# Grouped cross attention: another order of the dense pieces, key rows copied out by ScalarE, context split in one step

## The chip, the cores and the metric

One core of a Trainium2 chip. The metric is the device time of one execution in microseconds (us), as the median of several runs. All six sublayers run in one launch; the change touches the fifth, from about 2360 to 3330 us of the span.

## What is computed

A two-layer decoder with post-layernorm on x of shape (8, 256, 512); every sublayer adds its result to x and normalises. The fifth sublayer is the grouped cross attention, for which x is (8, 256, 512) and the context (8, 256, 512):

```python
q = (hidden_states @ Wq).reshape(B, S, 16, 128)
k = (encoder_hidden_states @ Wk).reshape(B, S_enc, 4, 128)
v = (encoder_hidden_states @ Wv).reshape(B, S_enc, 4, 128)
q = rms_norm(q, q_norm_w); k = rms_norm(k, k_norm_w)
k = jnp.repeat(k, 4, axis=2); v = jnp.repeat(v, 4, axis=2)
probs = softmax(einsum('bqhd,bkhd->bhqk', q, k) * 128 ** -0.5)
out = einsum('bhqk,bkhd->bqhd', probs, v).reshape(B, S, 2048) @ Wo
x = layernorm(x + out)
```

## The kernel before

**Units and steps.** `cross_attention_grouped` takes one sequence and half of the heads at a time: 8 sequences times 2 halves are 16 units, 8 heads (2 groups of 4) each. A unit's *period* is 8 steps, `n` = 0 to 7, one for each head. `grouped_schedule` (L1740) writes down the order of the work in a step, and all engines walk through that same list, each doing its own share of every item, in order. Every engine is an in-order queue, so an item that waits holds back all that stands behind it on that engine.

**Items.** Fixed in each step: `S` (scores of head n), `T` (transposes of the probabilities of head n-3, four 128x128) and `O` (probabilities times values of head n-4); heads below zero are those of the unit before. Between them stand the *pieces*: `k`, `v` (key and value rows from the context, 24 matmuls of 256 columns each), `q0_0`, `q0_1`, `q1_0`, `q1_1` (query rows of group 0 or 1, 12 matmuls of 512 columns), `yA0`, `yA1`, `yB0`, `yB1` (output projection of the previous unit, first and second half of its heads, 12 matmuls of 512 columns), and short groups of transposes: `xT0`, `xT1` (x of the next unit), `qT0_0` to `qT1_1` (query rows), `kT0`, `kT1` (key rows). The `dense` pieces are k, v, the q's and the y's. Every product is three matmuls on a high part and a rest of each operand (`split_matmul`, L105).

**Banks.** There are 8 PSUM banks. Scores use 2 and 3, T uses 4 and 5, O uses 6 and 7, and all pieces share banks 0 and 1 (`grouped_uses`). A piece is put into its bank only when the use of that bank before it is *freed* (`wait_bank`): by ScalarE's copy for a q (after the square, L2059, L2063), by VectorE's subtraction of the high part for the transposes and v (`rest`, L98, after ScalarE's `high`, L93), by VectorE's own product for kT (L2257, after ScalarE's L2117), by VectorE's addition into z for a y (L2187), and, for k, by VectorE's scaling of the key rows at the end of step 4 (L2263).

**What a head's scores do.** VectorE takes the row maxima from the bank (L2166) and scales them (L2171); ScalarE then takes two exponentials (L2070). As `S` stands first in a step, what ScalarE and VectorE do for the items of that step stands behind this.

**GpSimd.** It normalises the probabilities (L2007), takes inverse roots (L1996, `root`) and splits the next unit's context, two of its four chunks in step 1 and two in step 2 (`split_context`, L88 and L98).

**Waits of TensorE that the change touches.** S0 of a unit waits for `qT0_0` of the period before, S2 for `qT0_1`, S4 for `qT1_0`, S6 for `qT1_1`. The weights of the second half of the heads are rounded and subtracted during unit 7 and after (`SPLITS_AT`), by ScalarE and VectorE at the ends of steps.

**In order, with the bank in brackets, a period of the kernel before is:**

```
0: S  qT0_1[0] v[1]      T  kT1[0]           O
1: S  q1_0[1]            T  yA0[0]           O
2: S  q1_1[1]            T  xT0[0] yA1[1]    O
3: S  qT1_0[0] xT1[1]    T  k[0]             O
4: S  yB0[1]             T  qT1_1[1]         O   (VectorE: key rows scaled)
5: S  q0_0[0]            T  yB1[1]           O
6: S  q0_1[0]            T  kT0[1]           O
7: S  qT0_0[1]           T                   O
```

Of the kernel before, what the change touches and what calls it, by code (L numbers as in the profile page):

```python
# [15 lines left out]
ALU = mybir.AluOpType  # L16
# [3 lines left out]
P = 128  # L20
B = 8
T = 256
D = 512
KC = D // P
# [1683 lines left out]
HD = 128  # L1708
# [33 lines left out]
def grouped_schedule(prev, own, following):  # L1742

    steps = []
    for n in range(HH):
        step = []  # L1750
        if own:
            step.append(("S", "own", n))
        early = {0: [("qT0_1", "own"), ("v", "own")], 1: [("q1_0", "own")], 2: [("q1_1", "own")], 3: [("qT1_0", "own"), ("xT1", "next")],
                 4: [("yB0", "prev")], 5: [("q0_0", "next")], 6: [("q0_1", "next")], 7: [("qT0_0", "next")]}
        late = {0: [("kT1", "own")], 1: [("yA0", "prev")], 2: [("xT0", "next"), ("yA1", "prev")], 3: [("k", "next")],
                4: [("qT1_1", "own")], 5: [("yB1", "prev")], 6: [("kT0", "next")], 7: []}
        step += [(what, whose, None) for what, whose in early[n]]
        step.append(("T", "own", n - T_LAG) if n >= T_LAG else ("T", "prev", n + HH - T_LAG))
        step += [(what, whose, None) for what, whose in late[n]]
        step.append(("O", "own", n - O_LAG) if n >= O_LAG else ("O", "prev", n + HH - O_LAG))  # L1760
        there = {"prev": prev, "own": own, "next": following}
        steps.append([item for item in step if there[item[1]]])
    return steps


def grouped_uses(u, prev, own, following):

    banks = {"qT0_1": 0, "v": 1, "kT1": 0, "q1_0": 1, "yA0": 0, "q1_1": 1, "xT0": 0, "yA1": 1, "qT1_0": 0, "xT1": 1, "k": 0,  # L1770
             "yB0": 1, "qT1_1": 1, "q0_0": 0, "yB1": 1, "q0_1": 0, "kT0": 1, "qT0_0": 1}
    rings = {"S": 2, "T": 4, "O": 6}
    of = {"prev": 1 - u, "own": u, "next": 1 - u}
    out = []
    for step in grouped_schedule(prev, own, following):
        for what, whose, h in step:
            if h is None:
                out.append((f"{what}.{of[whose]}", banks[what]))
            else:
                out.append((f"{what}{h}.{of[whose]}", rings[what] + h % 2))  # L1780
    return out


def cross_attention_grouped(core, name, x_src, ctxT_src, x_dst, half_way, weights):
# [42 lines left out]
    with ExitStack() as ctx:  # L1827
# [162 lines left out]
        @block.gpsimd  # L1990
        def _(pool):

            def root(nth, part):
                cols = slice(0, 4 if part == 0 else 8)
                pool.wait_ge(mean_ready, nth)
                pool.tensor_tensor(rroot[:, part, cols], mean_squares[:, part, cols], core.minus_half[:, cols], ALU.pow).then_inc(rroot_ready, 1)  # L1996

            def split_context(w, c):

                high_part(pool, ctx_parts[0][:, c, :], context[:, c, :]).then_inc(context_rounded, 1)  # L2000
                pool.wait_ge(context_rounded, w * KC + (c + 1))
                subtract(pool, ctx_parts[1][:, c, :], context[:, c, :], ctx_parts[0][:, c, :]).then_inc(context_split, 1)

            def normalise(w, s):

                pool.wait_ge(inverse_ready, w * HH + (s + 1))
                pool.tensor_tensor(probs[:, s % 4], probs[:, s % 4], inverse[:, s, :].unsqueeze(2).broadcast_to([P, TT, S1]), ALU.mult)\  # L2007
                    .then_inc(normalised, 1)

            def period(x_now, prev, own, following):  # L2010
                w = x_now.w
                for n in range(HH):
                    if n == 1 and following:
                        pool.wait_ge(context_loaded, (w + 2) * 16)
                        if own:
                            pool.wait_ge(v_split, w + 1)
                    if n == 7 and following:
                        root(w * 3 + 5, 1)
                    if n == 0 and prev:
                        normalise(w - 1, HH - 1)  # L2020
                    if n > 0 and own:
                        normalise(w, n - 1)
                    if 0 < n < 3 and following:
                        split_context(w + 1, 2 * n - 2)
                        split_context(w + 1, 2 * n - 1)
                    if n == 3 and own:
                        root(w * 3 + 3, 2)
                    if n == 4 and following:
                        root(w * 3 + 4, 0)
                    if n == 6 and prev and (x_now.half == 1 and not (isinstance(w, int) and w == B)):  # L2030
                        pool.wait_ge(moved, x_now.b * STEPS)
                        pool.tensor_tensor(rstd[:, :], vareps[:, :], core.minus_half[:, 0:TT], ALU.pow).then_inc(rstd_ready, 1)

            every_unit(pool, period)

        @block.scalar
        def _(act):
# [9 lines left out]
            def period(x_now, prev, own, following):  # L2047
# [6 lines left out]
                def square(what, of, nth):  # L2054

                    wait_full(what, of)
                    if not (isinstance(nth, int) and nth < 2):
                        act.wait_ge(summed, nth - 1)
                    act.activation(squares[:, slot_of[what], :], psum[bank_of(x_now, what, of)][:, :], ACT.Square).then_inc(squared, 1)  # L2059
# [18 lines left out]
                for n, step in enumerate(grouped_schedule(prev, own, following)):  # L2078
                    for what, whose, h in step:
# [14 lines left out]
                            high_part_act(act, ctxT[0][:, h, :], psum[bank_of(x_now, f"O{h}", of)][:, 0:T]).then_inc(ctx_rounded, 1)  # L2094
                        elif what == "k":
                            square(what, of, of_w * 5)
                        elif what in ("q0_0", "q0_1", "q1_0", "q1_1"):
                            if what == "q0_0" and isinstance(of_w, int) and of_w == 0:
                                act.wait_ge(gain_ready, 2)
                            q_out(what, of, of_w * 5 + (1 + 2 * int(what[1]) + int(what[3])))  # L2100
                        elif what in ("qT0_0", "qT0_1", "qT1_0", "qT1_1"):
                            g, j = int(what[2]), int(what[4])
                            wait_full(what, of)
                            high_part_act(act, qT[0][:, g, 2 * j:2 * j + 2, :],
                                          psum[bank_of(x_now, what, of)][:, :].rearrange("p (h t) -> p h t", h=2)).then_inc(qT_rounded, 1)
                        elif what in ("xT0", "xT1"):
                            j = int(what[2])
                            wait_full(what, of)
                            high_part_act(act, xT[0][:, 2 * j:2 * j + 2, :],
                                          psum[bank_of(x_now, what, of)][:, :].rearrange("p (c t) -> p c t", c=2)).then_inc(xT_rounded, 1)  # L2110
                        elif what == "v":
                            wait_full(what, of)
                            high_part_act(act, v[0][:, of], psum[bank_of(x_now, what, of)][:, :].rearrange("p (t n) -> p t n", t=TT))\
                                .then_inc(v_rounded, 1)
                        elif what in ("kT0", "kT1"):
                            wait_full(what, of)
                            act.activation(kT[0][:, int(what[2]), :].bitcast(F32R), psum[bank_of(x_now, what, of)][:, 0:S1], ACT.Copy,  # L2117
                                           scale=gain[:, 0:1]).then_inc(kT_rounded, 1)
# [7 lines left out]
        def _(dve):  # L2126
# [19 lines left out]
            def period(x_now, prev, own, following):  # L2146
# [66 lines left out]
                for n, step in enumerate(grouped_schedule(prev, own, following)):  # L2213
                    for what, whose, h in step:
# [44 lines left out]
                        elif what in ("yA0", "yA1", "yB0", "yB1"):  # L2259
                            add_rows(what, of)  # L2260
                    if n == 4 and following:
                        dve.wait_ge(rroot_ready, (w + 1) * 3 + 1)
                        dve.tensor_tensor(k_rows[:, :, :].rearrange("p t (g d) -> p (t g) d", g=GH),  # L2263
                                          psum_of("k", 1 - u)[:, :].rearrange("p (a d) -> p a d", a=4),
                                          rroot[:, 0, 0:4].unsqueeze(2).broadcast_to([P, 4, HD]), ALU.mult).then_inc(free_of("k", 1 - u), 1)
                        wait_free("k", 1 - u)
                        dve.sem_inc(k_scaled, 1)
                    if own:
                        use = f"S{n}.{u}"
                        dve.wait_ge(free[x_now.bank(use)], x_now.count(use) + 2)  # L2270
# [9 lines left out]
        def _(pe):  # L2280

            def period(x_now, prev, own, following):
# [17 lines left out]
                for n, step in enumerate(grouped_schedule(prev, own, following)):  # L2300
                    for what, whose, h in step:
# [8 lines left out]
                        if what == "S":  # L2310
                            g = h // HG
                            if h == 0:
                                wait_free_in_last("qT0_0", u)
                            elif h % 2 == 0:
                                wait_free(f"qT{g}_{h % HG // 2}", u)
                            for t in range(TT):
                                ins = split_matmul(pe, out[:, t * S1:(t + 1) * S1], [part[:, g, h % HG, t * P:(t + 1) * P] for part in qT],
                                                   [part[:, g, :] for part in kT], start=True, stop=True)
# [620 lines left out]
```

## Time and profile before

| | us |
|---|---|
| median of 3 runs | 3930.24 |
| lowest and highest run | 3929.76, 3943.0 |
| the profiled execution | 3938.4 |
| its span, first to last instruction | 3936.6 |
| busy in the span: PE, DVE, ACT, POOL | 3200.7, 1837.3, 1257.3, 455.1 |
| mean granted TensorE clock | 0.924 of full speed |

PE is TensorE, DVE VectorE, ACT ScalarE, POOL GpSimd. PE's instructions overlap: one that shows 0.39 us may be followed 0.23 us after its start. The number in brackets at a row of a timeline is the idle time of the engine before it, with the instruction that ended it. In a row of the windows the granted clock is the column behind POOL.

### The profile page before, as it was taken

Reading aid. Unit: us, or ns where it says so; the run is one execution under the profiler, and the core shown is the slowest. Engines: PE = TensorE matmul, PEld = TensorE weight load, DVE = VectorE, ACT = ScalarE, POOL = GpSimd, SP = SyncE. Lnnn points to the kernel's source line nnn. Section 1 sums busy time; section 2 is a strip of 40 time slices with the busy share of each in tenths; the row PEclk is TensorE's granted clock in tenths of the full one; section 3 lists DMA queues with packets and bytes.
Section 4 is the critical chain, followed back from the end, with each engine's and each line's share of the span. In section 5 each row is a group of like instructions: output and inputs, shape, how many; then the busy total and the mean of one; then the engine's idle time right before and its main releaser. Section 6 shows DMA issues by size and latency. Waiting matters only on the chain. (4 is left out here: it accounts for less than half of the span.)

```text
span 3936.6 us, 48753 instructions
## 1 busy us (share of the span) xinstructions
PE 3200.7 (81%) x16434; PEld 2085.7 (53%) x16467; DVE 1837.3 (47%) x3379; ACT 1257.3 (32%) x3204; POOL 455.1 (12%) x469
## 2 busy tenths in 40 slices
PE   6999567778786599999788876888888887799894
PEld 5666312222221567877555545777777776444442
DVE  5666556666664212112166654555555555211113
ACT  2333234445444111111144434444444443111110
POOL 1000100000000200000100003232233232400002
PEclk9999879998987799999899988999999998899997
DMA  1000264444440300000100002111110100700323
GB/s 65 22 16 17 61 88 74 70 69 69 69 70 22 108 13 21 12 11 17 40 19 25 21 24 79 44 38 38 59 63 30 38 32 29 271 28 32 112 75 119
DMA packets 128286, 207.68 MB, mean 53 GB/s; under 512 B 9720, under 2 KB 60376, under 8 KB 128128
## 3 DMA queue, kind: packets, MB, share of 16 engines
q1 hardware_dynamic: 111424, 166.86, 16.6%
q0 software_dynamic: 7664, 27.40, 2.0%
q10 hardware_dynamic: 9040, 11.33, 0.9%
q8 instruction: 97, 1.59, 0.2%
q14 instruction: 61, 0.50, 0.0%
HBM read 146.87 MB, written 58.29 MB: 52 GB/s over the span
## 5 line engine op out<-in xcount | busy, mean ns | idle before, releaser
L1148 DVE TENSOR_REDUCE x_minus_max<-banks 128x2 f32<-128x1024 f32 x256 | 308.8, 1221 | 183.1 <-PE banks L1256 180.4
L1093 ACT ACTIVATE x_probs<-banks 128x512 f32<-128x512 f32 x512 | 290.8, 596 | 288.0 <-PE banks L1274 215.4
L1274 PE MATMUL banks<-x_stacked_q,x_stacked_k 105*128 105x512 bf16 x512 | 211.7, 425 | 77.3 <-ACT x_probs L1093 54.6
L481 ACT ACTIVATE a_probs<-banks,a_minus_max 128x128 f32<-128x128 f32 (+1 forms) x512 | 208.6, 425 | 145.3 <-DVE a_minus_max L564 143.6
L1256 PE MATMUL banks<-x_stacked_k,x_stacked_q 102*128 102x512 bf16 x512 | 176.1, 430 | 91.2 <-DMA x_stacked_k<-x_mask_parts_dram 65.7
L2070 ACT ACTIVATE x_probs<-banks,x_minus_max,x_rroot 128x256 f32<-128x256 f32 x256 | 142.1, 559 | 285.5 <-DVE x_minus_max L2171 285.5
L1274 PEld LDWEIGHTS banks<-x_stacked_q,x_stacked_k 105*128 105x128 bf16 x512 | 51.1, 101 | 302.4 <-ACT x_probs L1093 186.4
L2007 POOL TENSOR_TENSOR x_probs<-x_probs,x_inverse 128x512 f32<-128x512 f32 x128 | 141.5, 1105 | 595.7 <-DVE x_inverse L2271 595.7
L2718 DVE TENSOR_TENSOR m_h<-banks,m_silu 128x512 f32<-128x512 f32 x39 | 27.0, 692 | 318.1 <-PE banks L2834 164.5
L564 DVE TENSOR_REDUCE a_minus_max<-banks 128x2 f32<-128x512 f32 (+1 forms) x192 | 131.8, 687 | 82.3 <-remote 55.1
L1593 DVE TENSOR_TENSOR f_hT<-banks,f_silu 128x256 f32<-128x256 f32 (+1 forms) x88 | 37.3, 424 | 280.4 <-ACT f_silu L1519 280.4
L1285 PE MATMUL banks<-x_probs,x_v 128*32 128x512 f32 x1024 | 158.5, 695 | 6.9 <-ACT x_probs L1093 6.9
L1693 PE MATMUL banks<-f_w_down,f_hT 128*128 128x512 f32 (+1 forms) x352 | 154.0, 593 | 0.0
L2829 PE MATMUL banks<-m_w,m_xT 128*128 (+1 forms) x312 | 145.6, 611 | 3.2 <-issue 3.2
L2139 DVE TENSOR_REDUCE x_square_sums<-x_squares 128x4 f32<-128x512 f32 x80 | 54.9, 686 | 196.7 <-ACT x_squares L2059 196.7
L717 PE MATMUL banks<-a_k_of_head,a_qT 128*128 128x512 f32 x256 | 141.9, 640 | 1.8 <-issue 1.3
L105 PE MATMUL banks<-f_x_high,f_w_gate 128*128 128x256 f32 (+1 forms) x352 | 113.1, 321 | 36.9 <-DVE f_x_rest L98 36.9
L2815 PE MATMUL banks<-m_w,m_hT 128*128 (+1 forms) x312 | 140.4, 592 | 0.8 <-ACT m_hT L2617 0.8
L2834 PE MATMUL banks<-m_w,m_xT 128*128 (+1 forms) x312 | 140.3, 592 | 0.0
L105 PE MATMUL banks<-x_w_kv_high,x_context_high 128*128 128x256 f32 x256 | 91.7, 358 | 51.2 <-DVE x_qT_rest L98 41.2
L578 DVE COPY a_probsT<-banks 128x512 f32<-128x512 f32 x192 | 129.8, 683 | 4.5 <-PE banks L727 3.8
L727 PEld LDWEIGHTS banks<-ident,a_probs 128*128 128x128 f32 x768 | 90.8, 143 | 69.7 <-issue 52.2
(376 smaller groups left out, 7920.2 us busy)
## 6 DMA issues: line engine op xcount, KB each, us to landing
x_x<-x_after SPq DMA_DIRECT2D x24, 512.0 KB, 4.3
x_parts_dram<-x_parts SPq DMA_DIRECT2D x16, 768.0 KB, 8.9
x_stacked_q<-x_parts_dram SPq DMA_DIRECT2D x48, 256.0 KB
x_stacked_k<-x_parts_dram SPq DMA_DIRECT2D x48, 256.0 KB
x_after<-a_z SPq DMA_DIRECT2D x16, 512.0 KB, 2.8
x_after<-x_z SPq DMA_DIRECT2D x16, 512.0 KB, 2.8
x_context<-in_ctxT SPq DMA_DIRECT2D x16, 512.0 KB, 5.1
m_w<-in_m_g SPq DMA_DIRECT2D x8, 1024.0 KB, 5.4
```

Of the source, the lines that this page charges most:

```text
L105: ins = pe.matmul(out, stationary[a].bitcast(F32R), moving[b].bitcast(F32R), start=start and k == 0, stop=stop and k == len(pairs) - 1, ** ...
L481: ins = act.activation(probs[:, n % 3, i * width:(i + 1) * width], psum[uses.bank(use)][:, i * width:(i + 1) * width], ACT.Exp, bias=minus ...
L717: pe.matmul(bank[:, :], qT[:, c, P:T], k_of_head[:, h:h + 2, :], start=True, stop=False)
L1093: act.activation(probs[:, n % 8, :], psum[at.bank(f"exp{n}")], ACT.Exp, scale=SCALE)\
L1148: dve.tensor_reduce(minus_max[:, c % 2, h % 4, 2 * (n % 2):2 * (n % 2) + 2], at.pair(use), AX.X, ALU.max, negate=True)\
L1256: ins = pe.matmul(at.pair(use)[:, k, :], stacked[0][to][0:MAX_ROW, h, t * P:(t + 1) * P], stacked[1][to][0:MAX_ROW, h, :], start=True, sto ...
L1274: ins = pe.matmul(psum[at.bank(use)], stacked[1][u][:, h, s * P:(s + 1) * P], stacked[0][u][:, h, :], start=True, stop=True)
L1285: ins = pe.matmul(psum[6][32 * i:32 * i + 32, :], v[:, u, s, 4 * c + i, :], probs[:, (4 * n + i) % 8, :], start=s == 0, stop=s == PT - 1)
L1693: pe.matmul(psum[uses.bank(use)][:, :], hT[0:m, j, t * P:(t + 1) * P], w_down[0:m, j, :], start=j == 0, stop=False, skip_group_check=True)
L2007: pool.tensor_tensor(probs[:, s % 4], probs[:, s % 4], inverse[:, s, :].unsqueeze(2).broadcast_to([P, TT, S1]), ALU.mult)\
L2070: ins = act.activation(probs[:, s % 4, t, :], bank[:, t * S1:(t + 1) * S1], ACT.Exp, bias=minus_max[:, s, t:t + 1], scale=rroot[:, 1 + s / ...
L2829: ins = pe.matmul(psum[GATE + u], xT[:, u, c, :], weight(buffer, 0, c), start=c == 0, stop=c == KC - 1)
```

## The change

Three things. The items between S, T and O get another order and, with it, other banks, which now alternate strictly. ScalarE copies k out of its bank behind its square, which frees the bank, and VectorE scales the copied rows in place, at the same point as before (end of step 4). GpSimd splits all four chunks of the context in step 1; the root for group 1 is taken in step 2 instead of 3, that for group 0 of the next unit in step 6 instead of 7, and that for the layernorm in step 7 instead of 6. TensorE's waits of S are written out anew: S0 waits for kT0 and qT0_0 of the period before, S2 for qT0_1, S4 for qT1_0, S6 for qT1_1. A period is now:

```
0: S  v[0]               T  q1_0[1]              O
1: S  yA0[0]             T  q1_1[1]              O
2: S  xT0[0] kT1[1]      T  qT1_0[0] yA1[1]      O
3: S  xT1[0] qT1_1[1]    T  k[0]                 O
4: S  q0_0[1]            T  yB0[0]               O   (VectorE: key rows scaled)
5: S  q0_1[1]            T                       O
6: S  kT0[0]             T  qT0_0[1] yB1[0]      O
7: S  qT0_1[1]           T                       O
```

```diff
-        early = {0: [("qT0_1", "own"), ("v", "own")], 1: [("q1_0", "own")], 2: [("q1_1", "own")], 3: [("qT1_0", "own"), ("xT1", "next")],
-                 4: [("yB0", "prev")], 5: [("q0_0", "next")], 6: [("q0_1", "next")], 7: [("qT0_0", "next")]}
-        late = {0: [("kT1", "own")], 1: [("yA0", "prev")], 2: [("xT0", "next"), ("yA1", "prev")], 3: [("k", "next")],
-                4: [("qT1_1", "own")], 5: [("yB1", "prev")], 6: [("kT0", "next")], 7: []}
+        early = {0: [("v", "own")], 1: [("yA0", "prev")], 2: [("xT0", "next"), ("kT1", "own")], 3: [("xT1", "next"), ("qT1_1", "own")],
+                 4: [("q0_0", "next")], 5: [("q0_1", "next")], 6: [("kT0", "next")], 7: [("qT0_1", "next")]}
+        late = {0: [("q1_0", "own")], 1: [("q1_1", "own")], 2: [("qT1_0", "own"), ("yA1", "prev")], 3: [("k", "next")],
+                4: [("yB0", "prev")], 5: [], 6: [("qT0_0", "next"), ("yB1", "prev")], 7: []}
...
-    banks = {"qT0_1": 0, "v": 1, "kT1": 0, "q1_0": 1, "yA0": 0, "q1_1": 1, "xT0": 0, "yA1": 1, "qT1_0": 0, "xT1": 1, "k": 0,
-             "yB0": 1, "qT1_1": 1, "q0_0": 0, "yB1": 1, "q0_1": 0, "kT0": 1, "qT0_0": 1}
+    banks = {"v": 0, "q1_0": 1, "yA0": 0, "q1_1": 1, "xT0": 0, "kT1": 1, "qT1_0": 0, "yA1": 1, "xT1": 0, "qT1_1": 1, "k": 0,
+             "q0_0": 1, "yB0": 0, "q0_1": 1, "kT0": 0, "qT0_0": 1, "yB1": 0, "qT0_1": 1}
...
-                    if n == 7 and following:
+                    if n == 6 and following:
                         root(w * 3 + 5, 1)
...
-                    if 0 < n < 3 and following:
-                        split_context(w + 1, 2 * n - 2)
-                        split_context(w + 1, 2 * n - 1)
-                    if n == 3 and own:
+                    if n == 1 and following:
+                        for c in range(KC):
+                            split_context(w + 1, c)
+                    if n == 2 and own:
                         root(w * 3 + 3, 2)
...
-                    if n == 6 and prev and (x_now.half == 1 and not (isinstance(w, int) and w == B)):
+                    if n == 7 and prev and (x_now.half == 1 and not (isinstance(w, int) and w == B)):
...
                         elif what == "k":
                             square(what, of, of_w * 5)
+                            act.copy(k_rows[:, :, :].rearrange("p t n -> p (t n)"), psum[bank_of(x_now, what, of)][:, :])\
+                                .then_inc(free[bank_of(x_now, what, of)], 1)
...
                     if n == 4 and following:
+                        wait_free("k", 1 - u)
                         dve.wait_ge(rroot_ready, (w + 1) * 3 + 1)
                         dve.tensor_tensor(k_rows[:, :, :].rearrange("p t (g d) -> p (t g) d", g=GH),
-                                          psum_of("k", 1 - u)[:, :].rearrange("p (a d) -> p a d", a=4),
-                                          rroot[:, 0, 0:4].unsqueeze(2).broadcast_to([P, 4, HD]), ALU.mult).then_inc(free_of("k", 1 - u), 1)
-                        wait_free("k", 1 - u)
-                        dve.sem_inc(k_scaled, 1)
+                                          k_rows[:, :, :].rearrange("p t (g d) -> p (t g) d", g=GH),
+                                          rroot[:, 0, 0:4].unsqueeze(2).broadcast_to([P, 4, HD]), ALU.mult).then_inc(k_scaled, 1)
...
                             if h == 0:
+                                wait_free_in_last("kT0", u)
                                 wait_free_in_last("qT0_0", u)
-                            elif h % 2 == 0:
-                                wait_free(f"qT{g}_{h % HG // 2}", u)
+                            elif h == 2:
+                                wait_free_in_last("qT0_1", u)
+                            elif h == HG:
+                                wait_free("qT1_0", u)
+                            elif h == HG + 2:
+                                wait_free("qT1_1", u)
```

## Rows read from the trace of the kernel before

**Rows 1.** The page, part 2: the span in 40 slices of 98.4 us, tenths

```profile
PE   6999567778786599999788876888888887799894
...
PEclk9999879998987799999899988999999998899997
```

**Rows 2.** Waits of the stage, 2360 to 3330 us: who for whom, us, times, longest

```profile
PE banks L105 <- DVE x_qT_rest L98: 78.1, 32, 4.4
...
PE banks L105 <- DVE x_k_rows L2263: 22.7, 16, 4.7
PE banks L2358 <- DVE x_kT_rest L2257: 20.0, 16, 2.8
...
PE banks L105 <- ACT x_q_rows L2063: 9.0, 17, 2.1
...
PE banks L2358 <- DVE x_z L2187: 6.7, 15, 1.1
```

**Rows 3.** Groups by line, same stretch: busy, mean ns | idle before <-releasers

```profile
L105 PE MATMUL banks<-x_w_kv_high,x_context_high 128*128 128x256 f32 x256 | 91.7, 358 | 51.2 <-DVE x_qT_rest L98 41.2 <-DVE x_xT_rest L98 10.1
...
L105 PE MATMUL banks<-x_kT_high,x_qT_high 128*128 128x256 f32 x256 | 75.6, 295 | 36.9 <-DVE x_qT_rest L98 36.9
...
L2063 ACT COPY x_q_rows<-banks 128x512 f32<-128x512 f32 x64 | 37.4, 585 | 0.0
```

**Rows 4.** Timeline of PE, one ordinary unit of the first half: start, us, [idle before]

```profile
2698.06 0.50 PE L105 MATMUL banks<-x_w_o_high,x_ctxT_high 128*128 128x512 f32 x1 [0.37 <-ACT x_q_rows L2063]
...
2706.60 0.55 PE L105 MATMUL banks<-x_w_kv_high,x_context_high 128*128 128x256 f32 x1 [2.73 <-DVE x_qT_rest L98]
...
2729.54 0.40 PE L105 MATMUL banks<-x_w_q_high,x_xT_rest 128*128 128x512 f32 x1
2729.78 0.60 PE L2323 MATMUL banks<-ident,x_probs 128*128 128x128 f32 x4
...
2732.86 0.65 PE L2358 MATMUL banks<-ident,x_q_rows 128*128 128x128 f32 x4 [0.85 <-DVE x_kT_rest L2257]
...
2736.89 0.36 PE L105 MATMUL banks<-x_kT_high,x_qT_high 128*128 128x256 f32 x1 [2.22 <-DVE x_qT_rest L98]
```

**Rows 5.** Timeline of ACT, the last stall of that unit

```profile
2730.05 0.60 ACT L2059 ACTIVATE x_squares<-banks 128x512 f32<-128x512 f32 x1 [0.31 <-PE banks L105]
...
2734.35 0.56 ACT L2070 ACTIVATE x_probs<-banks,x_minus_max,x_rroot 128x256 f32<-128x256 f32 x1 [2.10 <-DVE x_minus_max L2171]
...
2735.44 0.58 ACT L93 CAST x_qT_high<-banks 128x512 fp32r<-128x512 f32 x1
```

**Rows 6.** Timeline of DVE, the same stretch

```profile
2731.65 0.69 DVE L98 TENSOR_TENSOR x_probsT_rest<-banks,x_probsT_high 128x512 fp32r<-128x512 f32 x1
2732.26 0.48 DVE L2257 SCALAR_TENSOR_TENSOR x_kT_rest<-banks,x_gain,x_kT_high 128x256 fp32r<-128x256 f32 x1
2732.65 0.41 DVE L98 TENSOR_TENSOR x_ctxT_rest<-banks,x_ctxT_high 128x256 fp32r<-128x256 f32 x1
...
2733.05 0.67 DVE L2166 TENSOR_REDUCE x_row_max<-banks 128x2 f32<-128x512 f32 x1
...
2736.06 0.69 DVE L98 TENSOR_TENSOR x_qT_rest<-banks,x_qT_high 128x512 fp32r<-128x512 f32 x1 [1.75 <-ACT x_qT_high L93]
```

**Rows 7.** Windows: us, busy (x) of PE PEld DVE ACT POOL, granted clock, DMA, GB/s

```profile
2706.50:2710.00 3.50, 3.40 (x16) 3.43 (x17) 1.15 (x2) 0.10 (x1) 0.00 (x0) 0.51 0.35 127
2736.80:2740.70 3.90, 3.81 (x19) 3.84 (x20) 1.80 (x5) 1.57 (x5) 1.04 (x1) 0.56 0.00 0
2450.00:2700.00 250.00, 218.88 (x1302) 193.06 (x1301) 131.56 (x269) 111.72 (x289) 74.08 (x87) 0.95 0.10 34
```

**Rows 8.** Timeline of PE, a unit of the second half

```profile
3029.97 0.65 PE L2358 MATMUL banks<-ident,x_q_rows 128*128 128x128 f32 x4 [1.36 <-DVE x_kT_rest L2257]
```

**Rows 9.** Timeline of PE, the unit in which the weights change

```profile
2827.25 0.58 PE L105 MATMUL banks<-x_w_kv_high,x_context_high 128*128 128x256 f32 x1 [4.40 <-DVE x_qT_rest L98]
```

**Rows 10.** One tile (key rows): duration ns min/median/max, first and last start

```profile
L2263 DVE TENSOR_TENSOR x_k_rows<-banks,x_rroot x16: 680/681/691, 2382.1 to 3247.6; 128x512 f32<-128x512 f32 x16
```

## The prediction, made before the changed kernel ran

> **What bounds the kernel now.** I read the slices first. In slices 25 to 34, the stage of the change, PE shows 7 or 8 tenths busy in nearly every slice and a clock of 9 or 8 tenths [rows 1]. The reader should see an engine that is nearly always at work and sometimes slow. Next, the tile of key rows gives one scaling per unit, 2382.1 to 3247.6 us for 16 of them, so a unit lasts 865.5 / 15 = 57.7 us [rows 10]. Then the waits, sorted: PE waits for VectorE's rest of a transposed query 32 times, 78.1 us in all, and for four other things 58.4 us together [rows 2]. The groups by line divide the 78.1 us into 41.2 us before the k piece and 36.9 us before S0 [rows 3]. A unit's PE timeline shows the same pattern each time: 0.37 us before yA1, 2.73 before k, 0.85 before qT0_0, 2.22 before S0 [rows 4]. Last the clock: behind the two long stalls the granted clock is 0.51 and 0.56 for 3.5 and 3.9 us [rows 7], that is, mostly the 1.2 GHz level instead of 2.4. This costs 3.5 x 0.49 = 1.7 us and 3.9 x 0.44 = 1.7 us. PE is the bound, and what can be won or lost is its stalls and what the clock adds to them.
>
> **What makes a long stall.** Rows 4 to 6 give the chain before S0, counted from the end of q0_1 at 2729.78: square at 2730.05, VectorE's rest of T at 2731.65, of kT0 at 2732.26, of O at 2732.65, maxima of S7 at 2733.05, exponentials at 2734.35, high part of qT0_0 at 2735.44, rest at 2736.06, PE at 2736.89: 7.11 us [rows 4 to 6]. The last 3.84 us of it start with the maxima. So whoever needs the bank or the data of a transposition that stands right behind an S waits for that S's maxima and exponentials, unless a dense piece lies between. I go through the new order with this.
>
> **What goes away.** (1) S0 now waits for pieces of step 6, with yB1 and S7 between: 36.9 us gone [rows 3]. (2) k's bank is freed by ScalarE's copy, and q0_0 stands on the other bank: 22.7 us (PE for k_rows) gone. (3) qT0_0 no longer shares kT0's bank: 20.0 us. (4) qT1_1 no longer follows yB0: 6.7 us. (5) yA1 no longer follows q1_1 closely: 9.0 us [rows 2]. Sum 95.3 us. Of it some 3 us stand ahead of the first S, where the same chain q0_1, kT0, qT0_0 runs alone, and stay: 92.
>
> **What stays.** k still follows S3, two transpositions and T, and needs the bank of the first of them, xT1 in place of qT1_0. Same engines, same queue: 2.73 us, no change [rows 4].
>
> **What comes.** (6) In step 2, qT1_0 needs bank 0 from xT0, with only kT1 (other bank) and T between. The chain from the end of q1_1 is the one above without the rest of T (0.61 us, 2731.65 to 2732.26) and of kT0 (0.39): 6.11 us [rows 6]. PE's work in that time is O, S, xT0, kT1, T. A T, kT, O and S took 2732.86 - 0.85 - 2729.78 = 2.23 us, and four more transposes are 0.5 (a group shows 0.60 with its tail) [rows 4]. Stall 6.11 - 2.23 - 0.5 = 3.4 us. yA1 needs kT1 only, which comes free while qT1_0 runs: nothing. (7) In step 6, yB1 needs bank 0 from kT0, with T and qT0_0 between. The chain from the end of q0_1 loses the 0.39 and ends with a rest of 0.48 instead of 0.69: 6.5 us. The key scaling and S5's exponentials stand in front of q0_1's square, as only one dense piece follows yB0; I take 0.4 us for that (estimate, from 3.84 us of S chain plus VectorE's addition and scaling against one q piece of 3 us). PE's work is 2.23 + 2 x 0.5 = 3.2. Stall 6.9 - 3.2 = 3.7 us. No row of before shows either stall as such. The nearest below is k's 2.73, the same chain without a square in front. The nearest above is 4.40, the same with a weight piece in the chain [rows 9]. I take 3.4 and 3.7, as the square is there and the weight piece isn't. Each occurs 15 times (the last unit has no following one): 15 x 7.1 = 106 us, with ends 82 and 132.
>
> **Minor terms.** Unit 7: (6) also gets the weight piece (4.40 - 2.73 = 1.7 us), and q0_0 of step 4 needs the piece of weights split at the end of step 3, which used to be one step further off; with ScalarE's and VectorE's share that is some 3 us. Together 5 us. The added copy of k is 16 x 0.59 us on ScalarE [rows 3], behind the square and ahead of O7's high part; O7 isn't needed before yB0, a q piece and more away: 0; without that cover 16 x 0.6 = 9 us. The context split takes GpSimd to one block in step 1; its next normalisation is that of head 1, needed by T1 three steps on: 0, and if it were late, T1 would show it. SP's loads of the context start a step earlier, x's at the same step: 0. The roots have their inputs at the new places; k_rows is scaled where it was, and VectorE's wait there is met long before. The layernorm's root in step 7 has VectorE's whole step before it: 0.
>
> **The clock.** From 2450 to 2700 us it is 0.95 [rows 7], so 250 x 0.05 = 12.5 us are lost in 250 / 57.7 = 4.3 units: 2.9 us a unit, for two long stalls. The small ones of 0.37 to 1.1 us show no drop. In the new order there are three long ones, of 3.4, 2.73 and 3.7 us. At 1.5 us for each that is 4.5 instead of 2.9: 1.6 x 15 = 24 us, with ends 0 (no drop more than now) and 15 x (3 x 1.7 + 1.7 - 2.9) = 58 (one more drop in a unit besides).
>
> The Trainium skill, "TensorE: Matmul & The Clock Gate", section "A second HAM failure mode: psum-queue depth-cycling", says that a kernel that cycles through PSUM banks can idle for such short times between groups, and so often, that the clock swings between its levels; that speaks against an order in which two banks alternate strictly. By that rule the new stalls pay the clock too and the 24 us stand; without it the sum is 24 us less.
>
> **Sum.** -92 + 106 + 5 + 24 = +43 us. Against the profiled execution 3938.4 + 43 = 3981; that execution lies 8 us above the median, whose forecast is 3930 + 43 = 3973.
>
> **Rivals.** (B) The new stalls are no longer than k's, because VectorE gets to the maxima earlier than I think: -92 + 82 + 5 = -5, and with the clock's 0 to 24 that is 3925 to 3949. For: k's stall is the same chain. Against: a q piece, with its square, stands right in front of both. (C) Faster, one mechanism: the kernel as written lets xT0 and kT0 be emptied ahead of the exponentials of S2 and S6 or under TensorE's backlog, so that (6) and (7) don't arise. Place: steps 2 and 6; price: all of the 92 us stay won, and the clock gets back the drop behind S0, 16 x 1.5 = 24: 3930 - 92 - 24 + 5 = 3819. The sum turns where the 30 new stalls s give -92 + 5 + 24 + 30 s = 0, at s = 2.1 us, and is faster by over 20 us below 1.4. For: PE ran ahead of ScalarE in other steps. Against: the list orders ScalarE's work behind S's exponentials, and 32 waits of before show it. (D) The clock falls for longer, as three stalls stand in one unit, two of them only a dense piece apart: the upper end of 58 us in place of 24, with long stalls in the second half, where the batch-norm steps already make the 0.85 a 1.36 [rows 8]: 3973 + 34 + 15 x 0.5 = 4015. (E) The change doesn't do what it says: if k's early copy didn't free the bank, 22.7 us would stay: yB0 would wait, 3973 + 23 = 3996.
>
> **How the numbers follow.** A measurement of this kernel can tell about 0.5%, 20 us, from no change. Forecast with its ends 0.66 and E 0.04: slower by over 20 us, but for a twelfth of it. B 0.13: mostly within 20 us. C 0.08: faster. D 0.09: slower. So faster 0.08, same 0.17, slower 0.75. The range 3932 to 4012 leaves out C, most of D, and a little at both ends.
>
> **What the profile would show.** Right: before the qT1_0 transposes (L2358), an idle time of 3.4 us ended by VectorE's rest of xT; before the first yB1 matmul (w_o), 3.7 us ended by L2257; before k 2.73 still; no wait of PE for k_rows and none before S0; a stretch of low clock behind each; key scalings 60.5 us apart. Wrong: if PE's waits for x_xT_rest and x_kT_rest sum to under 60 us, the chain is not what I think; if they are there but the clock's loss is that of before, only the 24 us fall.

## The result

| | before | after |
|---|---|---|
| median, us | 3932.0 (4 runs) | 3992.6 (4 runs, 3988.5 to 4003.0) |
| profiled execution, us | 3938.4 | 4003.0 |
| its span, us | 3936.6 | 4000.7 |
| mean granted clock | 0.924 | 0.913 |

The changed kernel takes 1.0152 times the time of the one before (95% interval 1.0125 to 1.018): 61 us more, where 43 were forecast. Its median of 3993 us lies inside the forecast range of 3932 to 4012.

The page of the changed kernel, the 40 slices (to be read against [rows 1]; a slice is now 100 us):

```profile
PE   6999568877875799999688857888788888699894
...
PEclk9999778898987899999899979999888989899997
```

PE stays at 7 to 8 tenths through the stage (slices 25 to 34), but its clock shows an 8 in four of them, 29, 30, 31 and 33, where it was 9 from slice 26 to 33 before.

The waits of PE in the stage, 2360 to 3400 us, for what, us in all, times, longest (to be read against [rows 2]):

```profile
PE banks L105 <- DVE x_kT_rest L2259: 60.6, 15, 5.3
...
PE banks L2364 <- DVE x_xT_rest L98: 51.5, 15, 5.8
...
PE banks L105 <- DVE x_xT_rest L98: 42.0, 16, 4.4
...
PE banks L105 <- DVE x_v_rest L98: 6.7, 6, 1.3
...
PE banks L2364 <- DVE x_qT_rest L98: 5.7, 2, 4.3
...
PE banks L105 <- DVE x_w_q_rest L98: 3.8, 1, 3.8
...
PE banks L105 <- ACT x_q_rows L2063: 3.2, 3, 1.5
```

Two new rows lead the list: the first matmul of yB1 behind kT's rest (60.6 us, 15 times) and the transposes of qT1_0 behind xT's rest (51.5 us, 15 times). The wait for k_rows is gone, and of the 78.1 us behind qT's rest 6.0 are left. The 42.0 us of xT's rest are k's old stall of 41.2 [rows 3] with another piece in the bank.

One ordinary unit on PE, its only idle times above 0.25 us:

```profile
2711.48 0.66 PE L2364 MATMUL banks<-ident,x_q_rows 128*128 128x128 f32 x4 [3.14 <-DVE x_xT_rest L98]
...
2722.06 0.36 PE L105 MATMUL banks<-x_w_kv_high,x_context_high 128*128 128x256 f32 x1 [2.73 <-DVE x_xT_rest L98]
...
2745.13 0.50 PE L105 MATMUL banks<-x_w_o_high,x_ctxT_high 128*128 128x512 f32 x1 [3.85 <-DVE x_kT_rest L2259]
```

3.14, 2.73 and 3.85 us. Before, such a unit had six, of which the long ones were 2.73 and 2.22 [rows 4]. Next, VectorE and ScalarE ahead of the first of these, in that order; q1_1 ended on PE at 2705.66:

```profile
2707.37 0.41 DVE L98 TENSOR_TENSOR x_ctxT_rest<-banks,x_ctxT_high 128x256 fp32r<-128x256 f32 x1
...
2707.77 0.67 DVE L2168 TENSOR_REDUCE x_row_max<-banks 128x2 f32<-128x512 f32 x1
...
2710.73 0.69 DVE L98 TENSOR_TENSOR x_xT_rest<-banks,x_xT_high 128x512 fp32r<-128x512 f32 x1 [1.74 <-ACT x_xT_high L93]
```

```profile
2705.93 0.60 ACT L2059 ACTIVATE x_squares<-banks 128x512 f32<-128x512 f32 x1 [2.28 <-PE banks L105]
...
2709.02 0.56 ACT L2070 ACTIVATE x_probs<-banks,x_minus_max,x_rroot 128x256 f32<-128x256 f32 x1 [1.74 <-DVE x_minus_max L2173]
...
2710.12 0.58 ACT L93 CAST x_xT_high<-banks 128x512 fp32r<-128x512 f32 x1
```

The reader is to see the same way as in [rows 5, 6], in another step: square 2705.93, O's rest 2707.37, maxima of S2 2707.77, exponentials 2709.02, high part of xT0 2710.12, its rest 2710.73, PE at 2711.48. From the maxima to PE it takes 3.71 us (3.84 before S0 of the old kernel), and 5.82 us from the end of q1_1.

The stall in step 6 has one thing more in front. q0_1 ended on PE at 2738.16, but its square had to wait for the exponentials of S5:

```profile
2737.60 0.56 ACT L2070 ACTIVATE x_probs<-banks,x_minus_max,x_rroot 128x256 f32<-128x256 f32 x1 [2.30 <-DVE x_minus_max L2173]
...
2738.70 0.59 ACT L2059 ACTIVATE x_squares<-banks 128x512 f32<-128x512 f32 x1
```

The square starts 0.54 us behind the end of q0_1, where it was 0.27 us in step 2, and from that end to yB1's first matmul at 2745.13 it takes 6.97 us.

The clock in an ordinary stretch, and the tile of key rows:

```profile
2450.00:2700.00 250.00, 211.44 (x1245) 186.70 (x1245) 126.29 (x255) 105.39 (x277) 68.11 (x77) 0.92 0.10 34
```

```profile
L2266 DVE TENSOR_TENSOR x_k_rows<-x_k_rows,x_rroot x16: 680/681/684, 2388.7 to 3313.2; 128x512 f32<-128x512 f32 x16
```

Granted clock 0.92 where it was 0.95 [rows 7]. The scalings are (3313.2 - 2388.7) / 15 = 61.6 us apart, 57.7 before [rows 10].

### The profile page after: what moved, and what is told of

It reads as the page before. It is cut to its first block and busy times, and to the rows that moved or that the text cites. A ratio compares the mean times of both kernels' runs of the same rounds, so it can differ in the third digit from the quotient of the medians.

```text
span 4000.7 us, 48773 instructions
## 1 busy us (share of the span) xinstructions
PE 3229.5 (81%) x16434; PEld 2107.9 (53%) x16467; DVE 1840.8 (46%) x3379; ACT 1259.5 (31%) x3220; POOL 455.2 (11%) x469
## 5 line engine op out<-in xcount | busy, mean ns | idle before, releaser
L105 PE MATMUL banks<-x_w_o_high,x_ctxT_high 128*128 128x512 f32 x256 | 127.4, 498 | 68.4 <-DVE x_kT_rest L2259 60.6
L727 PE MATMUL banks<-ident,a_probs 128*128 128x128 f32 x768 | 119.7, 280 | 11.6 <-DVE a_probsT L578 10.8
```

The lines of the kernel that those rows point to most:

```text
L105: ins = pe.matmul(out, stationary[a].bitcast(F32R), moving[b].bitcast(F32R), start=start and k == 0, stop=stop and k == len(pairs) - 1, ** ...
L727: ins = pe.transpose(psum[uses.bank(use)][:, j * P:(j + 1) * P], probs[:, n % 3, j * P:(j + 1) * P], core.ident[:, :])
```

## The experiments

All were timed against the kernel before on the same chip, whose median lay at 3935 to 3942 us in these runs. The changed kernel was timed in other runs, with the kernel before at 3932 us, so differences of microseconds between two changed kernels carry that spread of up to 10 us; the ratios, each against the kernel before on its own chip, carry less of it.

**The copy alone.** The order and the banks of before, with this only:

```diff
                         elif what == "k":
                             square(what, of, of_w * 5)
+                            act.copy(k_rows[...], psum[bank_of(x_now, what, of)][:, :]).then_inc(free[...], 1)
...
                     if n == 4 and following:
+                        wait_free("k", 1 - u)
                         dve.wait_ge(rroot_ready, (w + 1) * 3 + 1)
-                        dve.tensor_tensor(k_rows, psum_of("k", 1 - u), rroot ...)
+                        dve.tensor_tensor(k_rows, k_rows, rroot ...)
```

> The kernel before with ScalarE's copy of the key rows alone (order and banks of before). Theory of the stalls (a late-freed bank or operand costs PE its idle time and nothing else moves): the waits of PE for k_rows, 22.7 us in all, go, the others stay, so about 3910 us, 0.6% faster than before. Rival (the change is slower because ScalarE has more to do: 16 copies of 0.59 us in front of what follows on its queue): no gain, 3932 to 3942 us.

Measured: 3895.9 us, 0.991 times the kernel before (0.9886 to 0.9934): 39 us faster, more than expected. Waits of PE, then its two k pieces that lie one unit apart, then the clock of these two and of the ordinary stretch:

```profile
PE banks L105 <- DVE x_qT_rest L98: 76.8, 32, 4.4
...
PE banks L2359 <- DVE x_kT_rest L2259: 20.4, 16, 3.3
```

```profile
2627.49 0.36 PE L105 MATMUL banks<-x_w_kv_high,x_context_high 128*128 128x256 f32 x1 [2.73 <-DVE x_qT_rest L98]
...
2681.32 0.55 PE L105 MATMUL banks<-x_w_kv_high,x_context_high 128*128 128x256 f32 x1 [2.73 <-DVE x_qT_rest L98]
```

```profile
2627.40:2630.60 3.20, 3.11 (x26) 3.14 (x27) 1.14 (x2) 0.11 (x1) 0.00 (x0) 1.00 0.41 125
2681.30:2685.90 4.60, 4.58 (x26) 4.60 (x27) 1.06 (x2) 0.03 (x1) 0.00 (x0) 0.64 0.58 191
2450.00:2700.00 250.00, 220.84 (x1369) 193.97 (x1368) 137.80 (x282) 116.79 (x303) 76.11 (x86) 0.98 0.12 40
```

No wait of PE for VectorE's scaling is left (1.2 us behind the copy are, in the whole stage), while the waits for qT's rest (78.1 before) and kT's rest (20.0) are what they were. So the copy does what it is for, and its cost on ScalarE is not to be seen. PE's idle time in the stage fell only by 13 us, as 5 us came back ahead of kT1 and 3 us behind the q rows. The span fell by 45 us, but 8.4 of these lie ahead of the stage, in code that no edit touched; the stage itself became 37 us shorter. The other 24 us are the clock: PE was busy 24 us less with the same matmuls (table at the end of this section). The windows show where: both k pieces stood behind the same 2.73 us of idle time, yet one was granted 1.00 of the clock and took 3.1 us, the other 0.64 and took 4.5. In the stretch from 2450 to 2700 us the clock is 0.98 instead of 0.95.

**The split in two steps again.**

```diff
-                    if n == 1 and following:
-                        for c in range(KC):
-                            split_context(w + 1, c)
+                    if 0 < n < 3 and following:
+                        split_context(w + 1, 2 * n - 2)
+                        split_context(w + 1, 2 * n - 1)
```

> The changed kernel with the context split in steps 1 and 2 as before. Theory: GpSimd has nothing urgent in steps 1 and 2, so nothing moves, 3992 us within 4. Rival (the split in one block delays the probabilities of heads 0 and 1 or runs against VectorE): faster by 5 us or more.

Measured: 3993.6 us, 1.0149 (1.0128 to 1.017). The split in one go costs and gains nothing that can be measured, and the copy alone is a gain; what slowed the kernel is among the rest: the order with its banks, the steps of the roots, the waits of S. The last two were not undone alone, but the kernels with a mended order below keep them and lose the slowdown.

**Step 2 mended** (the lists in short).

```diff
-        early: 2: [("xT0", "next"), ("kT1", "own")]      late: 2: [("qT1_0", "own"), ("yA1", "prev")]
+        early: 2: [("xT0", "next"), ("yA1", "prev")]     late: 2: [("kT1", "own"), ("qT1_0", "own")]
-    banks: "xT0": 0, "kT1": 1, "qT1_0": 0, "yA1": 1
+    banks: "xT0": 0, "yA1": 1, "kT1": 0, "qT1_0": 1
```

> The changed kernel with yA1 set between xT0 and the next user of xT0's bank: step 2 is S xT0[0] yA1[1] T kT1[0] qT1_0[1] O. Theory: the 3.15 us stall ahead of qT1_0, 51.5 us in all, falls to the 0.6 us of yA1's addition, and with it one stretch of low clock per unit; 15 x (3.15 - 0.6 + 1.6) = 62 us, 3931 us. Rival (the time is set by the chain of maxima and exponentials, so PE only waits elsewhere): the waits before k grow by what is taken away, 3985 to 3993 us.

Measured: 3939.8 us, 1.0011 (0.9988 to 1.0034), 53 us less than the changed kernel. One unit on PE:

```profile
2607.21 0.80 PE L105 MATMUL banks<-x_w_o_high,x_ctxT_high 128*128 128x512 f32 x1 [3.83 <-DVE x_kT_rest L2259]
...
2635.49 0.44 PE L2376 MATMUL banks<-ident,x_k_rows 128*128 128x128 f32 x2 [0.56 <-DVE x_xT_rest L98]
2636.30 0.65 PE L2364 MATMUL banks<-ident,x_q_rows 128*128 128x128 f32 x4 [0.38 <-DVE x_z L2189]
...
2642.51 0.35 PE L105 MATMUL banks<-x_w_kv_high,x_context_high 128*128 128x256 f32 x1 [2.82 <-DVE x_xT_rest L98]
```

The 3.15 us before qT1_0 have become 0.56 before kT1 and 0.38 before qT1_0; k's stall grew by 0.09, step 6 kept its 3.83. The wait did not move. The gain is 9 us short of the forecast.

**Step 6 mended.**

```diff
-        early: 6: [("kT0", "next")]                      late: 6: [("qT0_0", "next"), ("yB1", "prev")]
+        early: 6: [("kT0", "next"), ("yB1", "prev")]     late: 6: [("qT0_0", "next")]
-    banks: "kT0": 0, "qT0_0": 1, "yB1": 0
+    banks: "kT0": 0, "yB1": 1, "qT0_0": 0
```

> The changed kernel with yB1 set between kT0 and the next user of kT0's bank: step 6 is S kT0[0] yB1[1] T qT0_0[0] O. Theory: the 3.83 us stall ahead of yB1, 60.6 us in all, falls to some 0.4 us ahead of qT0_0, with one stretch of low clock per unit less; 15 x (3.83 - 0.4 + 1.6) = 75 us, 3917 us. Rival (the wait moves, to S0 of the next unit above all): 3975 to 3993 us.

Measured: 3930.6 us, 0.9988 (0.9974 to 1.0002), 62 us less than the changed kernel. One unit on PE:

```profile
2611.72 0.65 PE L2364 MATMUL banks<-ident,x_q_rows 128*128 128x128 f32 x4 [1.48 <-DVE x_kT_rest L2259]
...
2635.16 0.66 PE L2364 MATMUL banks<-ident,x_q_rows 128*128 128x128 f32 x4 [3.15 <-DVE x_xT_rest L98]
...
2645.86 0.36 PE L105 MATMUL banks<-x_w_kv_high,x_context_high 128*128 128x256 f32 x1 [2.73 <-DVE x_xT_rest L98]
```

3.83 us have become 1.48, not 0.4, and the kernel is 14 us slower than forecast: one dense piece doesn't quite cover a chain of 6.97 us. The others stayed.

**Both mended.**

> The changed kernel with both the edits of e3_step2 and e4_step6. Theory: the two gains add up, 3993 - 53 - 62 = 3878 us, and of the long stalls only the 2.73 us before k is left. Rival (part of each gain is the same gain, since PE is then held by ScalarE and VectorE): 3905 us or more, with the wait before k grown.

Measured: 3878.6 us, 0.9826 (0.9798 to 0.9853). The two edits alone gave 53 and 62 us, and both together give 114. In shares of the kernel before it is 1.4 and 1.6 points alone and 3.3 together, with each ratio known to 0.1 to 0.3 points: the gains add up within the noise. Left in a unit are 2.82 us before k and 1.5 before qT0_0. The clock in the ordinary stretch:

```profile
2450.00:2700.00 250.00, 225.74 (x1415) 199.60 (x1414) 143.43 (x292) 121.15 (x313) 80.27 (x91) 0.98 0.12 40
```

0.98 with one long stall in a unit, 0.92 with three. With two it is anything between: 0.92 with step 2 mended, 0.95 with step 6 mended and in the kernel before, 0.98 in the kernel with the copy alone. The number of long stalls alone doesn't give the clock.

**The chain made longer.**

```diff
+        spare = sb("spare", [P, 512])
...
                                              accum_out=sums[:, s, t:t + 1])
+                    if s in (2, 3, 6):
+                        ins = act.copy(spare[:, :], bank[:, :])
                     ins.then_inc(free[bank_of(x_now, f"S{s}", u)], 1)
```

> The changed kernel with one copy more on ScalarE (128x512, some 0.48 us from start to next start, into a spare tile) behind the exponentials of S2, S3 and S6, ahead of what empties xT0, xT1 and kT0. It changes no bank, no order and nothing on VectorE or GpSimd. Theory: each of the three stalls lies on the way maxima, exponentials, high part, rest, so each grows by 0.5 us: 3.15 to 3.6, 2.73 to 3.2, 3.83 to 4.3, about 46 x 0.48 = 22 us in all and some more from the clock, 4015 to 4030 us. Rival (the stalls end with something else, VectorE's own queue or GpSimd, and the exponentials are only beside it): no growth, 3993 us within 5.

Measured: 4023.0 us, 1.0219 (1.0201 to 1.0237), 30 us more than the changed kernel. One unit on PE:

```profile
2586.55 1.11 PE L2367 MATMUL banks<-ident,x_q_rows 128*128 128x128 f32 x4 [3.63 <-DVE x_xT_rest L98]
...
2597.22 0.55 PE L105 MATMUL banks<-x_w_kv_high,x_context_high 128*128 128x256 f32 x1 [3.22 <-DVE x_xT_rest L98]
...
2621.85 0.80 PE L105 MATMUL banks<-x_w_o_high,x_ctxT_high 128*128 128x512 f32 x1 [4.33 <-DVE x_kT_rest L2262]
```

3.63, 3.22 and 4.33 us for 3.14, 2.73 and 3.85: each of the three grew by 0.48 to 0.49 us, the price of the copy on ScalarE. All three lie on the way through the exponentials.

**An order by the rule.** In each step S, a group of transposes in bank 1, a dense piece in bank 0, T, O:

```diff
+        early = {0: [("qT0_1", "own"), ("v", "own")], 1: [("kT1", "own"), ("q1_1", "own")], 2: [("qT1_0", "own"), ("yA0", "prev")],
+                 3: [("xT0", "next"), ("yA1", "prev")], 4: [("qT1_1", "own"), ("k", "next")], 5: [("xT1", "next"), ("yB0", "prev")],
+                 6: [("kT0", "next"), ("q0_0", "next")], 7: [("qT0_0", "next"), ("yB1", "prev")]}
+        late = {0: [("q1_0", "own")], 1: [], 2: [], 3: [], 4: [], 5: [], 6: [("q0_1", "next")], 7: []}
...
+    banks = {"qT0_1": 1, "v": 0, "q1_0": 1, "kT1": 1, "q1_1": 0, "qT1_0": 1, "yA0": 0, "xT0": 1, "yA1": 0, "qT1_1": 1, "k": 0,
+             "xT1": 1, "yB0": 0, "kT0": 1, "q0_0": 0, "q0_1": 1, "qT0_0": 1, "yB1": 0}
...
-        LOADS_AT = {(-1, 0): [4, 5], (0, 0): [6, 7], (0, 1): [8, 9], ..., (7, 1): [13, 14, 15, 16, 17],
+        LOADS_AT = {(-1, 0): [4, 5], (0, 0): [6, 7, 8], (0, 1): [9], ..., (7, 0): [13, 14], (7, 1): [15, 16, 17],
...
-                    if n == 6 and following:
+                    if n == 7 and following:
                         root(w * 3 + 5, 1)
...
-                                wait_free_in_last("qT0_1", u)
+                                wait_free("qT0_1", u)
```

> An order made by the theory: in each step S, one group of transposes in bank 1, one dense piece in bank 0, T, O (with q1_0 behind T in step 0 and q0_1 behind T in step 6, both in bank 1); k in step 4, xT1 in step 5, k's copy by ScalarE kept, the pieces of weights loaded a step earlier where they would else wait for x. Theory: no transposition's bank is needed before a dense piece has passed, so all long stalls go, and the low clock with them: of the changed kernel's 112 us of waits behind xT and kT and 42 us before k some 15 x 0.4 us are left, and the clock returns 16 x 4.5 us = 72 us, so 3993 - 145 - 72 = 3776 us. Rival (ScalarE's and VectorE's 4 us chain per head becomes the bound once PE doesn't wait; a step has 4.8 to 5.2 us of PE): the unit stays near 53 us, 3860 us or more.

Measured: 3842.9 us, 0.9744 (0.9718 to 0.977): 2.6% faster than before, 150 us less than the changed kernel, and 67 us more than expected. PE in a unit of the first half, and the clock:

```profile
2623.92 0.43 PE L2376 MATMUL banks<-ident,x_k_rows 128*128 128x128 f32 x2 [0.76 <-DVE x_xT_rest L98]
2624.76 0.50 PE L105 MATMUL banks<-x_w_q_high,x_xT_high 128*128 128x512 f32 x1 [0.40 <-DVE x_z L2189]
...
2629.02 0.50 PE L105 MATMUL banks<-x_w_q_high,x_xT_high 128*128 128x512 f32 x1 [0.76 <-DVE x_kT_rest L2259]
...
2642.81 0.50 PE L105 MATMUL banks<-x_w_q_high,x_xT_high 128*128 128x512 f32 x1 [0.39 <-DVE x_qT_rest L98]
```

```profile
2450.00:2700.00 250.00, 236.98 (x1496) 207.08 (x1495) 150.42 (x310) 125.10 (x333) 83.28 (x94) 1.00 0.14 47
```

Four short stalls, 2.3 us together, none at the low clock: in the first half a unit takes 2674.02 - 2623.92 = 50.1 us. (The first of these rows lies a unit after 2573.68 and one before 2674.02.) But in the second half:

```profile
2944.24 0.43 PE L2376 MATMUL banks<-ident,x_k_rows 128*128 128x128 f32 x2 [0.74 <-DVE x_xT_rest L98]
...
2950.07 0.50 PE L105 MATMUL banks<-x_w_q_high,x_xT_high 128*128 128x512 f32 x1 [1.47 <-DVE x_kT_rest L2259]
...
2966.24 0.50 PE L105 MATMUL banks<-x_w_q_high,x_xT_high 128*128 128x512 f32 x1 [2.78 <-DVE x_qT_rest L98]
```

0.74, 1.47 and 2.78 us; a unit takes 2998.68 - 2944.24 = 54.4 us. There VectorE also normalises the finished rows at the end of step 7, ahead of the maxima of S0, and q1_0 waits for the bank of qT0_1 behind these. That is where part of the expected gain went, the rival being right by a part: the chain of a head binds again once VectorE has more to do. Over the whole stage PE's idle time fell by 97 us from that of the changed kernel and its busy time by 56, where 145 and 72 were expected.

**The same, q1_0 a step later.**

```diff
-        early: 0: [("qT0_1", "own"), ("v", "own")], 1: [("kT1", "own"), ("q1_1", "own")]     late: 0: [("q1_0", "own")], 1: []
+        early: 0: [("qT0_1", "own"), ("v", "own")], 1: [("kT1", "own"), ("q1_0", "own")]     late: 0: [], 1: [("q1_1", "own")]
-    banks: "q1_0": 1, "kT1": 1, "q1_1": 0
+    banks: "kT1": 1, "q1_0": 0, "q1_1": 1
```

> The order of e6_pairs with q1_0 in step 1 (bank 0) and q1_1 behind T there (bank 1), so that no piece in step 0 waits for the bank of qT0_1. Theory: in the second half of the units the 2.4 to 3.0 us ahead of q1_0, which stand behind VectorE's normalisation of the finished rows and its maxima of S0, fall to about 1.5 us, and the first half keeps its 50 us a unit; 8 x (1.4 + 1) = some 20 us, 3823 us. Rival (the second half is held by something else, such as the root of the layernorm on GpSimd, or the wait goes whole to the next piece): 3840 us or more.

Measured: 3824.4 us, 0.9723 (0.9696 to 0.975), the fastest of all. In the second half:

```profile
2934.89 0.43 PE L2376 MATMUL banks<-ident,x_k_rows 128*128 128x128 f32 x2 [0.67 <-DVE x_xT_rest L98]
...
2940.71 0.50 PE L105 MATMUL banks<-x_w_q_high,x_xT_high 128*128 128x512 f32 x1 [1.48 <-DVE x_kT_rest L2259]
...
2956.89 0.44 PE L2376 MATMUL banks<-ident,x_k_rows 128*128 128x128 f32 x2 [1.49 <-DVE x_qT_rest L98]
```

The 2.78 us before q1_0 have become 1.49 before kT1, and a unit takes 2987.89 - 2934.89 = 53.0 us. Against the order before it (0.9744) the two intervals overlap; only the traces separate the two.

**The stage of all kernels side by side.** From PE's first transposition of x to the first one of the sublayer behind, in the profiled execution of each. All issue the same matmuls there (4800 or 4801 in each trace), so where PE is busy longer, it ran at a lower clock. Idle is the rest of the stretch. The stage starts at 2354 to 2365 us, and the spread of these starts belongs to no edit.

| kernel | stage, us | PE idle | PE busy | granted clock |
|---|---|---|---|---|
| before | 990.3 | 175.7 | 814.6 | 0.92 |
| changed | 1051.8 | 212.5 | 839.3 | 0.88 |
| copy alone | 953.6 | 163.0 | 790.6 | 0.95 |
| split in two steps | 1049.2 | 212.2 | 837.0 | 0.89 |
| step 2 mended | 1001.6 | 183.5 | 818.1 | 0.91 |
| step 6 mended | 987.5 | 177.2 | 810.3 | 0.92 |
| both mended | 932.8 | 145.8 | 787.0 | 0.94 |
| longer chain | 1084.1 | 236.1 | 848.0 | 0.87 |
| pairs | 899.0 | 115.7 | 783.3 | 0.96 |
| pairs, q1_0 later | 882.8 | 107.7 | 775.1 | 0.97 |

## Why the prediction held, and where it was off

- **What bounds.** PE, its stalls and its clock: right. Every change of time above came through these; ScalarE's 16 more copies and GpSimd's block cost nothing that can be measured.
- **What goes away**, 92 us forecast. Of the 95.3 us of [rows 2, 3] 11 are still there (qT's rest 6.0, q rows 4.2, z 0.8), where 3 were to stay: one wait of qT alone is 4.3 us, in unit 0, which the count took for an ordinary one. 84 went.
- **k's stall unchanged**: 2.73 and 2.73, right.
- **Step 2**, 3.4 us forecast, 3.14 measured: the chain took 5.82 us, not 6.11. **Step 6**, 3.7 forecast, 3.85 in the first half and 4.07 in the second: the chain took 6.97 us where 6.9 were forecast, and the exponentials of S5 stand in front of the square as was said, for 0.27 us in place of 0.4. With the unit of the weights (4.93 and 4.59) they sum to 112.1 us, where 106 and 5 were forecast; q0_0 waited 3.8 us for its weights besides, where 3 were counted in the 5.
- **What was missing from the sum.** 6.7 us in which yA0 waits for the bank of v (six times), behind VectorE's normalisation of rows in the second half, and 2.7 us more of O behind T's rest (8.2 against 5.5). Smaller waits took some 3 us away. The minor terms had looked at this normalisation only for its input, not for what stands behind it on VectorE. The order by pairs was expected too fast in part for the same reason.
- **The sum of stalls.** PE's idle time in the stage, summed over its groups by line, went from 176 to 213 us: +37, where -92 + 106 + 5 = +19 were forecast. This is the term that was mis-sized.
- **The clock**, +24 forecast. The span grew by 64.1 us, of which 2.3 lie ahead of the stage. In the stage PE was busy 25 us longer with the same matmuls. The size was right. Its working, about 1.6 us for each long stall in a unit, fits the two mended steps, which gave back 21 and 29 us of busy time for one stall each. It does not fit the copy alone, where both long stalls stayed, only short ones went, and 24 us came back. So that 24 and 25 agree is in part luck.
- **The rivals.** B fell, as both new stalls are longer than k's. C fell: xT0's high part stood behind the exponentials of S2, and the kernel with the longer chain shows that all three stalls go through them. D fell: the clock cost 25 us and not 58, and the second half added a fifth of a microsecond to the stall of step 6 and not half of one. E fell: PE has no wait for the key rows. It was also wrongly thought out: with VectorE's scaling behind yB0 in its queue, and yB0 waiting for k's bank, the two would wait for each other; the order needs the copy. That is argued from the queues, no kernel of the kind was run.
- The Trainium skill ("TensorE: Matmul & The Clock Gate", section "A second HAM failure mode: psum-queue depth-cycling") says that a kernel that cycles through banks can idle so often for short times that the clock swings. The changed kernel agrees, 0.92 against 0.95. But the order by pairs also has only two banks for all its pieces, and stood at 1.00 in the same stretch. Its four short waits in a unit, of 0.4 to 0.8 us, cost no clock there. What stands between two users of a bank makes the stall, not the cycling.

## What to carry to other kernels

In a kernel of in-order queues, ask of every transposition or other short item which long chain its engines do first, and put as much of PE's work between it and the next user of its bank as that chain lasts; here one dense piece of 3 us took 2.2 us (step 2) and 2.4 us (step 6) of idle time away in each unit. Order by pairs (short item, then dense piece, in banks of their own) instead of by strict alternation of banks: the same operations took 4.2% less time than in the changed kernel. Take the time of a stall that comes back in each unit twice, once as idle time and once as a low clock behind it, but keep a range for the second.

## What the runs showed of the hardware that was not expected

The same idle time doesn't always cost the clock. In the kernel with the copy alone, a k piece behind 2.73 us of idle time ran at the full 2.4 GHz level, and the same piece a unit later, behind the same 2.73 us, largely at 1.2 GHz. Both came after the same pieces in the same order. The scores S0 do the same across kernels. In the kernel before, they stood behind 2.15 us of idle time and ran at 0.61 of the clock; with the copy alone they stood behind 2.13 us and ran at 1.00 (the first row is of the kernel before, the second of the copy alone):

```profile
2678.70:2683.10 4.40, 4.36 (x24) 4.36 (x25) 2.21 (x6) 1.70 (x6) 1.04 (x1) 0.61 0.00 0
```

```profile
2654.80:2659.20 4.40, 4.34 (x37) 4.34 (x38) 2.46 (x7) 1.77 (x7) 1.04 (x1) 1.00 0.00 0
```

DMA traffic is not what tells the cases apart: these two had none, and k's piece ran at 0.51 beside 127 GB/s in the kernel before [rows 7] and at 1.00 beside 125 GB/s here. What does was not found: no run here moved a stall in time and left all else as it was, so it stays open. Its weight is not small: of the 37 us by which the stage of that kernel shrank, only 13 were idle time.
